# Shorter runs of GpSimd scatters, counted across chunks, with one scatter still in flight at each run's start

### What does this kernel compute?

```python
edge_index = jnp.stack([src, dst])
x = _layernorm(x + segment_sum(x[src], dst))                       # layer 0
for l in range(5):                                                 # layer 1: each l starts from x again,
    msg = relu(x[src] + edge_attr_32)                              # so the last one's out counts
    h = (1 + eps[l]) * x + segment_sum(msg, dst)
    out = relu(relu(h @ W1[l].T + b1[l]) @ W2[l].T + b2[l])
x = _layernorm(x + out)
x = _layernorm(x + segment_sum(x[cols] * edge_weight, rows) @ W)   # layer 2
x = _layernorm(x + segment_sum(norm * gate * x[src], dst))         # layer 3, sigmoid gate, degree norm
```

### Which lines change?

A run is four scatters instead of eight, and scatters are numbered through all chunks, so that a chunk's end is no run's end of its own. At a run's start GpSimd waits until all scatters but the one issued last have landed. The wait on all lanes at a chunk's end is gone. `spent` is raised at the run starts, once the scatters that it stands for are among those waited for.

```diff
+RUN = 4
+FLYING = 1
...
-        def landed(k, chunks, more=0):
-
-            return 16 * (chunks * len(range(k, G, LANES)) + more)
+        def wait_landed(eng, scatters):
+
+            for lane in range(LANES):
+                if scatters > lane:
+                    eng.wait_ge(scattered[lane], 16 * len(range(lane, scatters, LANES)))
 
         def wait_scattered(eng, chunks):
-            for k in range(LANES):
-                eng.wait_ge(scattered[k], landed(k, chunks))
+            wait_landed(eng, G * chunks)
...
-            def wait_run(c, g):
-                for lane in range(LANES):
-                    pool.wait_ge(scattered[lane], landed(lane, c.number, len(range(lane, g, LANES))))
+            room = [G * c + end for c in range(NCH) for _, end in SPANS[:-1]]
+
+            def wait_run(scatter):
+                wait_landed(pool, scatter - FLYING)
+                while room and room[0] <= scatter - FLYING:
+                    room.pop(0)
+                    pool.sem_inc(spent, 1)
...
                 for g in range(G):
-                    lane = g % LANES
-                    if g and lane == 0:
-                        wait_run(c, g)
-                    if g in (16, 32, 48):
-                        pool.sem_inc(spent, 1)
+                    scatter = G * c.number + g
+                    if scatter and scatter % RUN == 0:
+                        wait_run(scatter)
                     pool.indirect_dma_start(
                         out=slot_dram[c.number], out_offset=bass.IndirectOffsetOnAxis(ap=idx_now[:, c.slot, g:g + 1], axis=0),
-                        in_=recs[:, c.slot, g, :], in_offset=None).then_inc(scattered[lane], 16)
-                wait_run(c, G)
+                        in_=recs[:, c.slot, g, :], in_offset=None).then_inc(scattered[scatter % LANES], 16)
```

### What did one profiled run look like?

The page is one execution under the profiler, slowest core; times in us unless marked ns, Lnnn a source line. Parts: engine busy times, 40 slices in busy tenths (PEclk is TensorE's granted clock), DMA queues, the critical chain, the costliest instruction groups (busy, mean ns, idle before and its releaser), DMA issues. The chain is left out here.

```text
span 8373.3 us, 264918 instructions
## 1 busy us (share of the span) xinstructions
PE 5656.6 (68%) x110667; PEld 5231.8 (62%) x110667; DVE 6365.9 (76%) x7053; ACT 3118.7 (37%) x4113; POOL 4273.3 (51%) x4075
## 2 busy tenths in 40 slices
PE   5777775666566665777762222248888886999998
PEld 5666664555555565666661222248888886999997
DVE  8999997666666658888872232239999998999996
ACT  2333333666666641111110000018999990000000
POOL 4555666555555556666666666614444442222221
PEclk8888887999999987998886666669999997999998
DMA  6766213666666644555542222118888884666663
GB/s 129 140 116 112 39 23 95 167 167 167 168 166 167 167 120 113 133 134 133 132 121 55 59 62 56 48 57 281 279 279 280 282 267 140 197 200 196 200 197 99
DMA packets 1224726, 1243.72 MB, mean 149 GB/s; under 512 B 661235, under 2 KB 1017395, under 8 KB 1223733
## 3 DMA queue, kind: packets, MB, share of 16 engines
q1 hardware_dynamic: 846161, 753.26, 32.6%
q10 hardware_dynamic: 274786, 427.06, 18.7%
q0 software_dynamic: 103168, 54.68, 2.9%
HBM read 834.10 MB, written 400.43 MB: 147 GB/s over the span
## 5 line engine op out<-in xcount | busy, mean ns | idle before, releaser
L736 POOL DMA_INDIRECT slot_table<-recs,idx_now x3224 | 3250.1, 1008 | 2029.3 <-DMA slot_table<-recs,idx_now 1120.1
L748 POOL TENSOR_TENSOR msg<-msg 128x448 f32<-128x448 f32 x728 | 965.3, 1326 | 1827.4 <-DVE msg L1192 1019.4
L1629 PE MATMUL banks<-hot_d,msg 128*96 128x256 bf16 x8918 | 1228.3, 289 | 36.5 <-DVE hot_d L1018 13.0
L1661 PE MATMUL banks<-parts,lo_bc 128*128 128x32 bf16 x15288 | 446.6, 179 | 1184.6 <-DMA lo_bc<-source_marks 1155.1
L1661 PEld LDWEIGHTS banks<-parts,lo_bc 128*128 128x128 fp8e4 x15288 | 429.2, 98 | 1253.8 <-issue 993.7
L1459 ACT CAST agg<-agg 128x3584 fp8e4<-128x3584 bf16 x364 | 1147.6, 3178 | 148.0 <-DMA target_marks<-agg 100.3
L1629 PEld LDWEIGHTS banks<-hot_d,msg 128*96 128x96 bf16 x8918 | 1031.8, 129 | 98.5 <-ACT msg L1410 40.5
L1682 PE MATMUL banks<-x_win,agg 128*128 128x32 bf16 x30576 | 824.7, 177 | 63.4 <-DVE agg L1037 53.0
L1682 PEld LDWEIGHTS banks<-x_win,agg 128*128 128x128 bf16 x30576 | 799.7, 96 | 70.7 <-issue 65.8
L1018 DVE TENSOR_TENSOR hot_d<-lodl,banks 128x2560 bf16<-128x2560 bf16 (+2 forms) x442 | 743.9, 1683 | 0.0
L1018 DVE TENSOR_TENSOR hot_d<-lodl,iota_d 128x3584 bf16<-128x3584 bf16 x364 | 733.8, 2016 | 0.0
(11 more groups left out here) (212 smaller groups left out, 11158.8 us busy)
## 6 DMA issues: line engine op xcount, KB each, us to landing
dl_bc<-row_table SPq DMA_DIRECT2D x364, 448.0 KB, 5.2
target_marks<-agg SPq DMA_DIRECT2D x364, 448.0 KB, 3.5
dl_bc<-target_marks SPq DMA_DIRECT2D x364, 448.0 KB, 4.2
lo_bc<-row_table ACTq DMA_DIRECT2D x468, 320.0 KB, 3.7
slot_table<-zeros SPq DMA_DIRECT2D x52, 1617.0 KB, 11.2
rec_in<-slot_table ACTq DMA_DIRECT2D x364, 231.0 KB, 3.2
lo_bc<-source_marks ACTq DMA_DIRECT2D x364, 224.0 KB, 3.6
near<-source_marks SPq DMA_DIRECT2D x364, 224.0 KB, 2.6
```

The lines of the kernel that those rows point to most:

```text
L736: pool.indirect_dma_start(out=slot_dram[c.number], out_offset=bass.IndirectOffsetOnAxis(ap=idx_now[:, c.slot, g:g + 1], axis=0), in_=recs[ ...
L748: pool.tensor_tensor(msg3[:, n % ring, :, at + D:at + 2 * D], msg3[:, n % ring, :, at:at + D], top3[:, n % ring, :, at:at + D], ALU.subtra ...
L1629: mm = t.matmul(banks[0:3 * D, 6 + blk.par, 0:WIN], rows[:, g, :], hot[:, g // 2, :, g % 2], start=(blk.b == 0 and g == 0), stop=(blk.b == ...
L1661: mm = t.matmul(banks[:, blk.number % FOUND, D * g:D * g + D], near[:, kept_of(blk, g)], parts[:, blk.h0 + g, q, :], start=(q == 0), stop= ...
```

### How fast was the old version?

| | us |
|---|---|
| median of 3 runs | 8393.3 (8388.34 to 8396.91) |
| the profiled execution | 8375.25 |
| its span | 8373.3 |
| POOL (GpSimd) busy | 4273.3 (51%) |
| of that, 3224 scatters | 3250.1, mean 1008 ns |
| PE (TensorE) busy | 5656.6 (68%) |
| DVE (VectorE) busy | 6365.9 (76%) |
| ACT (ScalarE) busy | 3118.7 (37%) |

### What happened to the run time?

Change in run time: -0.22%.

The changed kernel takes 8375.66 us (median of 26 runs, 8363.98 to 8395.07) against 8395.54 us of the kernel before beside it (26 runs). The ratio is 0.9978, with a 95% interval of 0.9972 to 0.9984: 20 us faster, where 195 were forecast. Single executions spread over more than 20 us, and the profiled one of the changed kernel happens to be longer (span 8384.5 us) than the profiled one of before (8373.3 us). So the two traces show how the time is made up; the gain itself is read from the medians.

What follows compares the result with a forecast made beforehand. The prediction took GpSimd's scatter stream as the bound: 806 waits of 1.25 us plus 780 us of short gaps make 1788 us idle against 2014 us, gaining 226 us less some 30 us for lane waits; 8200 us, range 7980 to 8430.

Steps and rivals of the forecast that it cites:

- a wait of 1.25 us at the new run ends: At the 806 new run ends on GpSimd: an estimate giving 1788 us idle, a gain of 226 us.
- 2014 us for today: GpSimd stream's idle time before the change: 1120.1 us at ends of runs plus 894.4 us in short gaps.
- The first reading: At run ends: landings keep their latency, the wait falls from 2.76 to 1.49 us, gain only 33 us.
- the second reading: At run ends: median landing leaves 0.56 us, a quiet end 0.80 us; last scatters of eight seem to land later.
- A queue that fills within a run: Landings queue up within a run, so runs of four, all landed, would wait 2.07 us: about 8640 us.
- the waits on eight lanes: At run starts on GpSimd: eight lane waits at twice as many run ends cost some 30 us.
- the stream sets the end one for one: Behind the last scatter: an earlier one moves everything forward by nearly the same time, up to 896 us.
- The prediction's way to the other side: At run ends: wait shrinks only to about 1.9 us, idle 2311 us, kernel 8690 us; slower by over 0.2%: 0.19.

### Why was the prediction wrong?

**The main cause: a shorter run does not make a scatter land sooner to speak of, so two waits, each shorter by about the time of one scatter, cost as much as the one wait that they replace.** The forecast was 8200 us; the change gave 8375.66 us against 8395.54 us, a ratio of 0.9978 (0.9972 to 0.9984). From the start of the scatter waited for to the next start GpSimd needs 4.11 us in the kernel before and 4.03 us after; with runs of four and nothing left in flight it is 3.88 us, with runs of eight counted across chunks 4.16 us, with runs of seven and one in flight 4.08 us. In the mean, one scatter in flight takes 1.40 us off a wait (3.11 to 1.71 us). Of that 1.32 us is the distance of two starts (1.27 us where nothing disturbs the issue), and 0.08 us is the slightly shorter time above. But there are 805 waits instead of 415: 1291 us became 1380 us, the short gaps fell from 867 to 778 us, and the idle time of the stream is 2158 us before and after.

**The step that failed: a wait of 1.25 us at the new run ends.** The prediction priced the new stream's idle time as 806 such waits and 780 us of short gaps, 1788 us, where it had 2014 us for today. It had two readings of the trace. By one, landings keep their latency, a wait falls from 2.76 to 1.49 us, and the gain is 33 us. By the other, the median landing of 2.8 us left only 0.56 us to wait, and so the last scatters of a run were thought to land late because they queue up. It took a value between the two, and that value was the whole forecast gain. Measured: 1.71 us in the mean and 1.40 us in the median. At 806 run ends the 0.46 us between 1.25 and 1.71 us are 371 us.

The first reading had the mechanism right, but that its 33 us are near the measured 20 us is luck. Its 2.76 us is the mean of 406 gaps that the profile puts down to a landing, and 51 of these are short gaps of 0.30 us; the run ends inside chunks waited 3.15 us in the mean. From there the same step gives 3.15 - 1.27, or 1.88 us, and an idle time of some 2295 us. On the other side, the 2014 us for today left out some 140 us at the chunks' ends, so that the 2158 us after compare with 2158 us and not with 2014 us. The time after lies inside the stated range, 7980 to 8430 us, only because the range reached past no gain at all.

Three things were wrong with the second reading.

- The landing is not the end of the wait. In the kernel before, the median scatter waited for landed 2.8 us after its start by the trace, and the next scatter started 0.77 us after the landing at the soonest and 0.88 us in the mean of 364 run ends. With 2.24 us from the start of the scatter waited for to the end of the last issue, 2.8 + 0.88 - 2.24 is 1.44 us, close to the median gap measured, 1.40 us. The prediction left the 0.88 us out.
- A quiet run end does not stand for the stream. Its wait of 2.07 us, less 1.27 us, gave 0.80 us, and that came true in the quiet stretch from 4500 to 5000 us, with 0.78 us in the median. From 1500 to 3000 us the median was 1.77 us.
- The median of landings does not stand for the early scatters of a run. The trace does not give the landing of every scatter: in the kernel before it gives 728 of 3224, all of the seventh and eighth scatters of their runs, 2.80 and 2.81 us in the median, 3.36 and 3.27 us in the mean. So there was nothing in it to show that the last ones land later than the rest.

The test was to wait for everything after four scatters as after eight: the kernel took 9298 us, with 2.88 us at a run end. In like stretches the wait after four scatters was nearly that after eight: 3.12 us against 3.22 us from 1500 to 3000 us, and 2.36 us in both from 4500 to 5000 us. A queue that fills within a run would have given about 8640 us.

The Trainium skill, "DMA: Bandwidth & Descriptors", section "Anatomy of one DMA — SWDGE (gpsimd) path", gives a DMA issued from GpSimd a fixed cost of about 2.0 us, most of it the confirmation that the last byte has landed. The traces agree that the time is mostly fixed, with 2.1 us as the shortest landing, 2.8 us as the median, and nearly the same waits after four scatters as after eight; in the busier stretches it is longer (in the mean 3.3 us from 1500 to 3000 us, 2.4 us from 4500 to 5000 us, both in the kernel before).

**Where the balance lies.** For eight scatters, one wait g becomes two of g - 1.27 us, and one short gap of 0.30 us goes. That is even at g = 2 x 1.27 + 0.30 = 2.84 us. By this sum the change gains where landings are quicker and loses where they are slower. In the quiet stretch from 4500 to 5000 us the run end was 2.36 us in the mean, and the changed kernel issues 335 scatters where it was 320. From 1500 to 3000 us it was 3.22 us, and there are 904 for 907. In the first thousand microseconds it was 5.04 us, and there are 440 for 470. That last loss is one of a few long waits: those over 4.5 us were 23 with 221 us in this stretch, and after the change 33 with 282 us, while the other waits there fell from 2.21 to 0.97 us and gained. So leaving one scatter in flight did not make the long waits fewer; what causes them is not shown. Over the whole stream the run end was 3.11 us, and the idle time came out even and not worse because the mean wait shrank by 1.40 us and not by 1.27 us.

**What the number of run ends is worth.** With runs of seven and one in flight (one run), the mean wait was 1.75 us as with runs of four, but 460 of them came to 804 us instead of 1380 us, and the kernel took 7918 us. So the wait for the last but one does pay; runs of half the length spent what it gained. In that kernel GpSimd issued 1021 scatters between 1500 and 3000 us, so no limit of the path stood at the 904 and 907.

**What the 20 us are.** Runs of eight, counted across chunks, took 8380.43 us against 8390.56 us of the kernel before beside them, a ratio of 0.9984 (0.9972 to 0.9996). Dropping the wait at the chunk's end thus accounts for about 10 us; whether the rest of the 0.22% is from the runs of four is within the intervals and stays open. The prediction put the waits on eight lanes, at twice as many run ends, at 30 us. With the four needed lanes alone at each run end the kernel took 8321.95 us, a ratio of 0.9913 (0.9892 to 0.9934), and the mean gap was 0.05 us shorter, 42 us over 805 run ends. That is 3220 waits fewer, as many as eight lanes at 403 more run ends are, so the term had the right size. It also means that runs of four with the four waits stand some 60 us below runs of eight counted across chunks; with the eight waits that lead is gone to within the intervals.

**What held: the stream sets the end one for one.** The prediction took the stream of scatters to bound the kernel, so that an earlier last scatter moves the end by as much. From the last scatter's start to the end of the span there were 2897 us before and 2899 us after, 2900 us with runs of four all landed and 2901 us with runs of seven, although the last scatter started anywhere from 5015 to 6396 us. The prediction's way to the other side, a wait that shrinks only to 1.9 us and a slower kernel (8690 us), had its wait nearer to the measured 1.71 us than the 1.25 us of its sum.

### What carries over to other kernels?

Time in flight taken off a wait is worth the number of waits times the time that one more transfer covers, so first ask what the change does to the number of waits: halving the run and leaving one in flight breaks even, by the sum above, where the wait is twice the issue distance and a short gap more (2.84 us here), while the same one in flight in runs of seven was worth 473 us. Price a wait from the start of the transfer waited for to the next start on the engine, not from the landing that the trace shows, and look at which transfers that landing was recorded for. A queue that builds up within a batch is a claim to test before it is priced: the gap after a short batch against that after a long one, in one stretch, answers it.

### What did the hardware show that was not expected?

- From a scatter's landing in the trace to the next start on GpSimd that waited for it there were 0.77 us at the shortest and 0.88 us in the mean in the kernel before (364 run ends), and 0.77 and 0.87 us with runs of four all landed (805 run ends). The shortest landing was 2.1 us after the scatter's start, and the shortest time to the next start 2.89 us, in both.
- With eight waits at each run's start, the shortest time from a scatter's start to the start that waits for it differed with the place of its lane in the fixed order of these waits: in runs of seven with one in flight 2.54 us for the first lane, 2.99 us for the third, 3.16 us for the fifth, 2.91 us for the eighth (57 or 58 run ends each). No run here shows why.
- Waiting on the four needed semaphores at a run's start on GpSimd and not on all eight, when the others were long fulfilled, made the mean gap there 0.05 us shorter (1.71 to 1.66 us); the order of the waits changed with their number.
- In the changed kernel the two record copies between chunks put 0.75 us (median of the 26 chunk starts that are no run's start) between two scatters where a short gap is 0.30 us, so going across a chunk without a drain costs GpSimd only some 0.45 us.
